# Odd cores of a pair: projection and prefix state in one interleaved block, with the border between the cores moved from token 1408 to 1280

**Profiler page.** How to read it: one execution, slowest core, us unless ns; L and a number is a source line. 1 busy time by engine, 2 the same in 40 slices (tenths; PEclk the granted TensorE clock), 3 DMA queues, 4 the chain that set the end, 5 groups by cost and what they waited for, 6 DMA issues and landing times. The chain is left out here.

```text
span 793.9 us, 10317 instructions; the slowest of 8 cores (769.7 to 793.9 us)
## 1 busy us (share of the span) xinstructions
PE 666.4 (84%) x3688; PEld 479.5 (60%) x3688; DVE 551.3 (69%) x1035; ACT 417.2 (53%) x652; POOL 277.2 (35%) x165
## 2 busy tenths in 40 slices
PE   3979878999999699999998598866666688998885
PEld 1656667888888578889983145455111116876764
DVE  0796776776777557755565946767786776999954
ACT  2754342232222245432325548655888878998940
POOL 3420463021100010025513510310555544999950
PEclk9999987999999879999999799987898997999998
DMA  5524303000000000000002000000000003111220
GB/s 108 176 57 158 159 1 85 0 1 1 1 0 1 0 1 1 2 1 1 2 7 80 0 7 0 8 0 1 0 1 0 1 1 75 52 60 42 54 73 33
DMA packets 20515, 24.91 MB, mean 31 GB/s; under 512 B 5332, under 2 KB 15702, under 8 KB 20198
## 3 DMA queue, kind: packets, MB, share of 16 engines
q1 hardware_dynamic: 20454, 24.15, 10.6%
HBM read 22.53 MB, written 1.61 MB: 30 GB/s over the span
## 5 line engine op out<-in xcount | busy, mean ns | idle before, releaser
L2225 DVE TENSOR_TENSOR_SCAN h<-da,state,PS 128x384 f32<-128x384 f32 (+1 forms) x128 | 99.0, 859 | 6.5 <-PE PS L2080 5.2
L997 DVE SCALAR_TENSOR_TENSOR acc<-PS,rw,acc 128x192 f32<-128x192 f32 x192 | 70.7, 413 | 34.6 <-PE PS L914 16.6
L1930 DVE TENSOR_TENSOR tok<-PS,u 128x1536 f32<-128x1536 f32 (+1 forms) x48 | 75.8, 1620 | 23.5 <-PE PS L1963 16.0
L1990 ACT ACTIVATE PS<-dt,a_neg 128x1536 f32<-128x1536 f32 (+1 forms) x48 | 68.1, 1428 | 10.5 <-DVE tok L1930 10.0
L1903 POOL TENSOR_TENSOR da<-da,u 128x1536 f32<-128x1536 f32 (+1 forms) x16 | 50.9, 3183 | 64.5 <-ACT da L1985 64.5
L2208 POOL TENSOR_TENSOR hc<-h,c_sb 128x768 f32<-128x768 f32 (+1 forms) x43 | 66.5, 1565 | 14.6 <-DVE h L2225 13.9
L2080 PE MATMUL PS<-ident,tok 128*128 128x128 f32 x320 | 59.4, 292 | 11.5 <-DVE h L2225 7.1
L825 POOL TENSOR_TENSOR mix<-attn,rw 128x1024 f32<-128x1024 f32 x16 | 30.4, 1904 | 108.0 <-PE PS L1242 78.9
L914 PE MATMUL PS<-wmoh_hi,xhi 128*128 128x512 f32 x192 | 63.0, 410 | 3.1 <-POOL xlo L874 3.1
L1963 PE MATMUL PS<-tok,h 128*16 128x512 f32 x264 | 52.7, 653 | 15.2 <-DVE tok L1930 15.1
L914 PE MATMUL PS<-wmoh_lo,xhi 128*128 128x512 f32 x192 | 61.7, 403 | 0.0
(11 more groups left out here) (284 smaller groups left out, 1578.8 us busy)
## 6 DMA issues: line engine op xcount, KB each, us to landing
toep<-kernel_rows SPq DMA_DIRECT2D x1, 4096.0 KB, 20.2
scratch<-in_Wmoh SPq DMA_DIRECT2D x2, 1536.0 KB, 8.7
c_sb<-bc_rows SPq DMA_DIRECT2D x16, 192.0 KB, 3.1
xT<-in_xT SPq DMA_DIRECT2D x4, 512.0 KB, 8.9
tok<-in_x SPq DMA_DIRECT2D x1, 2048.0 KB, 13.8
c_sb<-bc_rows SPq DMA_DIRECT2D x16, 128.0 KB, 2.9
wo_in<-in_Wo SPq DMA_DIRECT2D x1, 1024.0 KB, 5.7
w_x_in<-in_W_in SPq DMA_DIRECT2D x2, 512.0 KB, 5.8
```

What stands on the lines that cost most here:

```text
L997: op = dve.scalar_tensor_tensor(acc[:, i % 2, e % 4, :], expert(e), rw[:, i, e:e + 1], acc[:, i % 2, e % 4, :], ALU.mult, ALU.add)
L1930: dve.tensor_tensor(product(k), shaped(exps, x, k), u[:, :, cols(steps[k][0])], ALU.mult).then_inc(wr_d, 1)
L1990: act.activation(shaped(exps, x, k), dt[:, :, cols(g)], ACT.Exp, scale=a_neg[:, n:n + 1])\
L2225: dve.tensor_tensor_scan(h[:, s_ % 2, m, 0:width], da[:, s_ % 2, m, 0:width], fill_bank(("b", s_, m))[:, 0:width], first, ALU.mult, ALU.ad ...
```

**Timings so far.**

| what | value |
| --- | --- |
| time, median of 3 runs | 794.49 us (793.65 to 794.50) |
| the profiled execution | 795.68 us, span of its slowest core (core 3) 793.9 us |
| odd cores 1, 3, 5, 7 | 791.6, 793.9, 791.6, 788.2 us |
| even cores 0, 2, 4, 6 | 771.8, 769.7, 770.9, 775.2 us |
| core 3: busy PE, DVE, ACT, POOL | 84%, 69%, 53%, 35% |
| core 3: projection block | about 418 to 532 us |
| core 3: prefix state | about 532 to 657 us |
| core 3: scan, first and second quarter | 663 to 727, 727 to 765 us |
| core 3: output | 765 to 794 us |

**Task.**

```python
# every batch row of x (4 of them, 2048 tokens, 256 channels) passes through:
# layer 0: a wave branch over the tokens, a mixture of 16 attention heads (causal), layer norms
# layer 1, the selective scan ("mamba"), D_INNER = 512, D_STATE = 16, D_CONV = 4:
xz = x @ W_in
x_in, z = jnp.split(xz, 2, axis=-1)
x_c = lax.conv_general_dilated(x_in.transpose(0, 2, 1), conv_w, window_strides=(1,), padding=[(D_CONV - 1, 0)],
                               dimension_numbers=('NCH', 'OIH', 'NCH'), feature_group_count=D_INNER) + conv_b[None, :, None]
x_conv = jax.nn.silu(x_c.transpose(0, 2, 1))
A = -jnp.exp(A_log)
Bm, Cm = jnp.split(x_conv @ W_x, 2, axis=-1)
dt = jax.nn.softplus(x_conv @ W_dt + b_dt)

def step(h, ins):
    u_t, dt_t, B_t, C_t = ins
    dA = jnp.exp(dt_t[:, :, None] * A)
    h = dA * h + (dt_t * u_t)[:, :, None] * B_t[:, None, :]
    y_t = jnp.einsum('bdn,bn->bd', h, C_t)
    return (h, y_t)
...
y = ys.transpose(1, 0, 2)
y = y + x_conv * D
y = y * jax.nn.silu(z)
return y @ W_out
# then layer norms, and a mixture of 8 experts over the first 512 tokens
```

**Modification.** The border of a pair is at token 1280, so an odd core writes 768 tokens in quarters of 384 and 384, and an even core 1280. On odd cores one new block replaces the projection block and the prefix block. It computes the first 1024 tokens' inputs, then starts the steps of the prefix state. These are 80 steps over groups of two tiles (10 tiles, 16 states). Between them it places the rest of the projection of tokens 1024 to 2047: channel groups 1 to 3 of the input projection, their taps, and all of dt in pieces of 512 tokens. The taps and dt are read from PSUM, without the copies to SBUF. Products have three buffers instead of two and lie where dt times u was; consecutive steps write different rows of the PSUM bank. Even cores keep the old projection block. The engines' names stand before their parts below; `k` counts the 80 steps.

```diff
-SPLIT = 1408
+SPLIT = 1280
...
-SECOND = Part(SEQ, SPLIT, [(SPLIT, 384), (SPLIT + 384, 256)], False)
+SECOND = Part(SEQ, SPLIT, [(SPLIT, 384), (SPLIT + 384, 384)], False)
...
+            if part.start:
+                with ExitStack() as g:
+                    late_inputs(part, g, tile, sem, bank, ident, ones, xT, w_dt, w_x, cw, cb, bdt, a_neg, bc_dram, u, dt, dtu, b_cols,
+                                da, h, halo, bc, kept, state, weights)
+            else:
+                with ExitStack() as g:
+                    J = projection(nc, part, g, tile, sem, bank, ident, xT, w_x_in, w_dt, w_x, cw, cb, bdt, a_neg, bc_dram, u, dt,
+                                   dtu, b_cols, turned, tok, da, h, c_sb, halo, bc, weights)
...
-            if part.start:
-                with ExitStack() as g:
-                    prefix_state(nc, part, g, tile, sem, bank, ident, ones, tok, u, dt, dtu, b_cols, a_neg, da, h, state)
...
+def late_inputs(part, s, tile, sem, bank, ident, ones, xT, w_dt, w_x, cw, cb, bdt, a_neg, bc_dram, u, dt, dtu, b_cols, da, h,
+                halo, bc, kept, state, weights):
...
+    FRONT, REST = SPAN, before - SPAN
+    slots = da[:, :, :, :].rearrange("p a m n -> p (a m n)")
+    xc = slots[:, 0:3 * SPAN].rearrange("p (w n) -> p w n", w=3)
+    spare = slots[:, 3 * SPAN:4 * SPAN]
+    rest_after = slots[:, 0:KI * (REST + 1)].rearrange("p (m n) -> p m n", m=KI)
-    WIDE = 3
...
-    exps = [bank(1, WIDE), bank(1 + WIDE, WIDE)]
...
+    units = [(half, m) for half in range(2) for m in range(KI)]
+    in_bank = [4, 2, 6, 0, 4, 6, 6, 6]
+    late_dt = [(m, j) for j in range(2) for m in range(KI)]
+    groups = [range(g, min(g + 2, tiles)) for g in range(0, tiles, 2)]
+    S, FRONT_STEPS = len(steps), FRONT // (2 * P) * STATE
+    by_pool = [k for k in range(S) if k % 4 == 1]
+    by_dve = [k for k in range(S) if k % 4 != 1]
+    exps = [bank(4, 2), bank(2, 2)]
+    products = [dtu[:, r, 0:SPAN] for r in range(3)]
+    in_place = [spare, dtu[:, 3, 0:SPAN]]
+    IN_PROJ = {5: 0, 6: 8, 7: 16}
+    DT, EVERY = 36, 4
...
         @block.gpsimd
+            pool.memset(flat_h[:, 0:tiles * STATE * STATE + 32], 0.0).then_inc(cleared, 1)
+            pool.wait_ge(weights.w_dt_in, 16)
+            pool.tensor_copy(w_halves[0][:, :, :], w_dt[:, :, :]).then_inc(wh, 1)
+            pool.wait_ge(wh, 1)
+            pool.tensor_tensor(w_halves[1][:, :, :], w_dt[:, :, :], w_halves[0][:, :, :].bitcast(F32), ALU.subtract)\
+                .then_inc(wl, 1)
+            for v in range(KI):
+                low(pool, v, ul)
+            pool.wait_ge(wk, 3)
+            pool.wait_ge(wk_dve, 1)
             for x, k in enumerate(by_pool):
                 pool.wait_ge(ex_p, x + 1)
                 pool.tensor_tensor(product(k), product(k), u[:, :, cols(steps[k][0])], ALU.mult).then_inc(wr_p, 1)
...
+                if k == 5:
+                    low(pool, 4, ul)
+                elif k == 29:
+                    low(pool, 5, ul)
+                elif k == 33:
+                    low(pool, 6, ul)
...
         @block.tensor
+            in_proj(2)
+            in_proj(3)
+            pe.wait_ge(cv, 1)
+            in_proj(4)
+            pe.wait_ge(weights.w_dt_in, 16)
+            pe.wait_ge(uu, KI)
+            dt_proj(0)
+            pe.wait_ge(wl, 1)
+            pe.wait_ge(ul, KI)
+            dt_proj(1)
+            pe.wait_ge(du, 1)
+            dt_proj(2)
+            turn_dtu(0)
+            pe.wait_ge(cv, 5)
+            turn_sums(0)
+            pe.wait_ge(du, 2)
+            dt_proj(3)
+            for m in (1, 2):
+                pe.wait_ge(wk, m)
+                turn_dtu(m)
+                pe.wait_ge(rk, m)
+                turn_sums(m)
+            pe.wait_ge(wk, 3)
+            for k in range(KI):
+                last = bc_slice(0, k)
+            last.then_inc(bcr, 1)
+            turn_b(0)
+            pe.wait_ge(rk, 3)
+            turn_sums(3)
+            turn_dtu(3)
+            pe.wait_ge(du, KI)
+            pe.wait_ge(cleared, 1)
+            pe.wait_ge(wk_dve, 1)
+            clear(0)
             pe.wait_ge(bw, 1)
-            pe.wait_ge(dtk, tiles)
...
             for k, (g, n) in enumerate(steps):
                 if k in by_pool:
                     pe.wait_ge(wr_p, by_pool.index(k) + 1)
                 else:
                     pe.wait_ge(wr_d, by_dve.index(k) + 1)
                 for j, i in enumerate(groups[g]):
-                    last = pe.matmul(bank(0)[32 * j:32 * j + STATE, :], b_wide[:, i, n, :],
+                    row = 32 * (2 * (k % 2) + j)
+                    last = pe.matmul(bank(0 if k < FRONT_STEPS else 1)[row:row + STATE, :], b_wide[:, i, n, :],
                                      product(k)[:, :, j * P:(j + 1) * P], start=False, stop=True,
-                                     tile_position=(0, 32 * j), skip_group_check=True)
+                                     tile_position=(0, row), skip_group_check=True)
                 last.then_inc(mm, 1)
+                for v, first in IN_PROJ.items():
+                    if first <= k < first + 2 * KC:
+                        if k == first:
+                            if v == 5:
+                                pe.wait_ge(bk, 1)
+                            else:
+                                pe.wait_ge(cv, v)
+                        last = in_proj_slice(v, k - first)
+                        if k == first + 2 * KC - 1:
+                            last.then_inc(pr, 1)
+                if 27 <= k < 27 + KI:
+                    if k == 27:
+                        pe.wait_ge(uu, 2 * KI)
+                    last = bc_slice(1, k - 27)
+                    if k == 26 + KI:
+                        last.then_inc(bcr, 1)
+                if k == 33:
+                    turn_b(1)
+                y, q = (k - DT) // EVERY, (k - DT) % EVERY
+                if 0 <= y < 2 * KI and q < 3:
+                    if y == 0 and q == 0:
+                        pe.wait_ge(ul, KI + 3)
+                        pe.wait_ge(ul_dve, 1)
+                        pe.wait_ge(cv, 2 * KI)
+                    if y >= 2 and q == 0:
+                        pe.wait_ge(du, KI + y - 1)
+                    last = late_dt_slice(y, q)
+                    if q == 2:
+                        last.then_inc(dr, 1)
+                m, q = (k - DT - 9) // EVERY, (k - DT - 9) % EVERY
+                if 0 <= m < KI and q == 0:
+                    pe.wait_ge(dd, KI + m + 1)
+                    if m == 0:
+                        pe.wait_ge(bk, 2)
+                    else:
+                        pe.wait_ge(rk, KI + m)
+                    turn_late(m, dtu[:, m, FRONT:before], wt)
+                if 0 <= m < KI and q == 2:
+                    pe.wait_ge(wk_dve, m + 2)
+                    turn_late(m, rest_after[:, m, 1:REST + 1], rt)
+                if k == FRONT_STEPS - 1:
+                    pe.wait_ge(rk, 2 * KI)
+                    clear(1)
+                    pe.wait_ge(bw, 2)
...
+            pe.wait_ge(sk, 2)
+            by_state(2)
...
         @block.scalar
+            def first_tap(v):
+                half, m = units[v]
+                src = bank(in_bank[v], 2)
+                act.wait_ge(pr, v + 1)
+                if v >= 3:
+                    act.wait_ge(uu, v - 2)
+                act.activation(xc[:, v % 3, :], src, ACT.Identity, bias=cb[:, m:m + 1], scale=cw[:, m, TAPS - 1:TAPS])
+                if half == 0:
+                    act.activation(halo[:, m, :], src[:, SPAN - TAPS + 1:SPAN], ACT.Copy).then_inc(cp, 1)
+                else:
+                    act.drain().then_inc(cp, 1)
+            first_tap(0)
+            first_tap(1)
+            silu(0)
+            first_tap(2)
+            silu(1)
+            high(0)
+            first_tap(3)
+            silu(2)
+            high(1)
+            first_tap(4)
+            silu(3)
+            high(2)
+            high(3)
+            silu(4)
+            act.preload_act_table_set("natural_log_exp_and_others")
+            act.activation(a_neg[:, :], a_neg[:, :], ACT.Exp).then_inc(weights.a_exp, 1)
+            exp_ln(0, dtu[:, 0, 0:FRONT])
+            exp_ln(1, dtu[:, 1, 0:FRONT])
+            exp_ln(2, dtu[:, 2, 0:FRONT])
+            keep_dtu(0)
+            keep_sums(0)
+            exp_ln(3, dtu[:, 3, 0:FRONT])
+            keep_dtu(1)
+            keep_sums(1)
+            keep_dtu(2)
+            keep_sums(2)
+            copy_bc(0)
+            keep_b(0)
+            keep_sums(3)
+            act.wait_ge(rk, KI)
+            act.wait_ge(weights.a_neg_ready, 1)
+            act.wait_ge(wk_dve, 1)
+            for k in range(S):
+                if k == FRONT_STEPS:
+                    act.wait_ge(rk, 2 * KI)
                 decay(k)
+                if k == 2:
+                    high(4)
+                elif k == 6:
+                    first_tap(5)
+                elif k == 14:
+                    first_tap(6)
+                elif k == 22:
```

(215 more changed lines are left out.)

150 lines of the change are left out of this document (101 added, 49 removed).

**Estimate beforehand.** Only the odd cores' path from 418 us on was taken to count. From 794.5 us, the block takes off 35.5 and the border's scan and output add 28.5, about 788 us, range 774 to 804.

**After the run.** Slower: a run takes 2.2% more time than it did.

The kernel became slower. Its time went from a median of 794.5 us to 816.04 us (runs of 809.05, 811.43, 820.66 and 861.56 us), and the ratio is 1.0225 with a 95% interval of 1.0139 to 1.0311, so whether by 2% or more is not settled. They are 790.0 us before (84 spans) and 806.5 us after (17 spans), which is 16.5 us more. The even cores' spans beside them fell from 771.5 to 732.4 us. So the distance within a pair grew from 18 to 74 us: an even core is done 74 us before its odd one.

The account below looks back on a forecast made before the run.

Parts of the forecast that it names:

- The new block was to save 35.5 us: Odd cores, projection and prefix state: the interleaved block takes about 203.5 us, 35.5 less than the old 239 us.
- The even cores lose 128 tokens and do not set the end: Even cores lose 128 tokens of every stage, so the odd cores set the end (793.9 against 775.2 us before).
- The first part, up to the first step, takes 75 us: Start of the odd cores' block: input projection, taps of five units, dt of 1024 tokens, transposes, from 418 to 493 us.
- The instructions of the steps: Odd cores' 80 steps: ScalarE's 80 exponentials at 1.11 us, 89 us; VectorE's 60 products at 1.22 us, 73 us.
- The 80 steps with the late projection take 125 us: Odd cores' steps: ScalarE 115 us and VectorE 112 us, both nearly full and waiting for each other, so 125 us.
- The final state takes 3.5 us: End of the odd cores' block, behind the 80 steps: 3.5 us for the final state.
- The scan grows by 26 us: Odd cores' scan: its second quarter becomes like the first, 64 us instead of 38, with nothing hidden.
- The output grows by 2.5 us: Odd cores' output: one more tile adds about 2.5 us, an estimate.
- The way to the other side that I named: Odd cores' block: late pieces stall steps to 140 us, first part at least 80, kernel about 808 us; slower had 0.30.
- The break-even: Odd cores' block must win 28.5 us of the old 239 us (418 to 657) to pay for the new border.

**Why the prediction was wrong.**

I forecast 788 us (774 to 804), faster. The kernel's median was 816.04 us, its fastest execution 809.05 us, and the odd cores' span grew by 16.5 us.

The main cause of the slowdown is the border, which the new block did not pay for. With only the border of a pair moved from token 1408 to 1280 and the old blocks kept, the kernel took 809.77 us and its odd cores 806.4 us, against 790.0 us before and 806.5 us with the whole change. The odd cores were already the slower ones of each pair (790.0 to 771.5 us); the border gave them 128 more tokens to scan and write. The new block was to save 35.5 us and saved next to nothing: at the new border it reaches the state in 231.3 us where the old blocks take 232.0, and the spans do not differ beyond 0.1 us.

Point by point:

- *The even cores lose 128 tokens and do not set the end.* Right: 732.4 us.
- *The first part, up to the first step, takes 75 us.* Right: 73.0 us (416.8 to 489.8). Taps from PSUM took 1.31 us each (12 in 15.69 us) where those from SBUF took 2.06 (18 in 37.01 us).
- *The instructions of the steps: exponentials 1.11 us, products 1.22 us.* Right: 1.107 and 1.217 us.
- *The 80 steps with the late projection take 125 us.* This is the step that failed. They took 155 us (489.8 to 644.9). I added up the busy time of ScalarE and VectorE, 115 and 112 us, and allowed 10 us for waits. These two sums were near: VectorE 115.9 us, ScalarE 107.7 us in 156 us. Their waits were 40 to 48 us, not 10. TensorE was not in my sum at all, and it was the busiest, 125.5 us, as much as I gave the whole stretch. Runs account for half of the 30 us too many. Moving the sum over 256 tokens out from between softplus and product took 10.7 us off the odd cores: the product of two SBUF tensors then no longer starts behind GpSimd's (0.69 instead of 2.79 us), and the late cycle of four steps takes 7.4 us instead of 10.2. Cutting the late input projections' matmuls from 512 to 64 columns took off 5.7 us; both together 15.9 us, with the steps at 143.5 instead of 158.6 us (measured to the first VectorE instruction behind the state). Doing those matmuls in pairs, two steps earlier, gained nothing (807.4 us): the waits only moved. The other half is not settled. The trace of the changed kernel has VectorE's products waiting 23.1 us for exponentials, in part while ScalarE does three SiLUs and two table loads (539.4 to 545.0 us), and ScalarE waiting 26.5 us for VectorE's clip of the late dt (the step ahead of its softplus), with the steps' next exponentials behind it in its fixed order; 16.9 us of that are left with the sum moved. No run isolates either.
- *The final state takes 3.5 us.* Right: 3.2 us.
- *The scan grows by 26 us.* Too much: it grew by 16.6 us, an error to the kernel's good, which hid part of the other. I took 727 us for the border of the two quarters, where the timeline had only ended one of its groups of 72 scans; a quarter of 16 steps has 64. By form, the 64 scans of 384 columns took 58.0 us and the 64 of 256 columns 41.0 us in the kernel before, which gives 17.
- *The output grows by 2.5 us.* Too little: 4.2 us.

The way to the other side that I named, fixed orders that stall each other, ending at 808 us, is close to what happened in kind; its number is luck. It had steps of 140 us, a first part of 80 and 28.5 us for scan and output; they came with 155, 73 and 20.8, and the misses nearly cancel. It deserved more than the 0.30 given to slower.

The break-even was also hard to reach for another reason: at the old border, the new block made the odd cores 5.5 us slower (795.5 us), since its groups of two tiles turn 64 steps into 96 there; the last 16, over a single tile, alone took 10 us. With groups of two the two exponential buffers take four PSUM banks instead of six, which makes room for the late projection; the price is the larger number of steps.

**What to carry to other kernels.**

When work moves between two cores of a pair, look first at which of them ends last: work moved to the slower one must be paid for in full by something measured, and here the move cost 16.4 us against a block that won 0.7 us in the trace and nothing in the spans. No run moved the border the other way, towards the even cores, which had 18 us to spare before. When independent work is laid between the steps of a pipeline whose three engines pass short buffers around, busy time summed by engine is only a floor, and the sum has to be made for every engine; follow one cycle by hand, with the instruction each engine is stuck behind. And place a VectorE instruction with two SBUF inputs where GpSimd is idle: a small one that started 0.46 us behind a GpSimd instruction lasted until 0.54 us after that one's end.

**What the runs showed of the hardware.**

A product of 512 columns with two SBUF inputs took 2.79 us beside a running GpSimd product of 1024 columns and 0.69 us when it started first, while a product with one input in PSUM kept 1.21 to 1.23 us wherever GpSimd stood. Even an instruction of two columns with two SBUF inputs took 2.16 us when it started 0.21 us behind a GpSimd product of 2.35 us (504.94 us, core 5 of the kernel with the late input projections' matmuls in pairs).

The small matmuls of the steps overlapped in TensorE where several steps were queued: one step took 1.04 us, three queued steps 1.90 us together. With a slice of the late input projection between each two steps, step and slice ran one behind the other, and the steps started 2.03 us apart. From the timeline of TensorE, core 3 of the changed kernel:

```profile
512.34 1.04 PE L2092 MATMUL PS<-dtu,h 128*16 128x512 f32 x4
513.31 1.12 PE L1976 MATMUL PS<-xT,w_x_in 128*128 128x512 f32 x2
514.37 1.04 PE L2092 MATMUL PS<-dtu,h 128*16 128x512 f32 x4
515.33 1.13 PE L1976 MATMUL PS<-xT,w_x_in 128*128 128x512 f32 x2
516.39 1.90 PE L2092 MATMUL PS<-dtu,h 128*16 128x512 f32 x12
520.35 1.04 PE L2092 MATMUL PS<-dtu,h 128*16 128x512 f32 x4 [2.07 <-DVE dtu L2364]
```

The granted clock moved between its two levels (1.2 and 2.4 GHz) within the steps. On core 3 of the changed kernel it was 0.50, the lower level, from 540 to 550 us, behind 10 us in which TensorE was busy for 6.7; a step's four matmuls, 1.04 us at 520.35 us, took 1.90 us at 543.25 us. It was 1.00 from 610 to 630 us, with TensorE busy for 19.8 of 20 us, but also from 500 to 510 us with 5.6 of 10 us. What the low stretches cost the kernel was not measured.
